# The rounds of two threshold searches on VectorE: a loop with a register, or written out

**Profiler page.** One profiled execution on the slowest core, in us unless ns is written; L12 is line 12 of the kernel. 1 busy time (PEld: TensorE's weight loads), 2 busy tenths in 40 slices (PEclk: granted clock), 3 DMA queues, 4 the chain that ended last, 5 costly groups with the idle time before them and its releaser, 6 DMA issues.

```text
span 1736.4 us, 25026 instructions
## 1 busy us (share of the span) xinstructions
PE 1496.4 (86%) x10173; PEld 1158.0 (67%) x10173; DVE 1126.3 (65%) x1954; ACT 802.9 (46%) x1237; POOL 124.0 (7%) x124
## 2 busy tenths in 40 slices
PE   6998696999940038899999999999999999999998
PEld 6843485864730037767968778687786867867877
DVE  6758898526999999656465564655646556565662
ACT  5746641347888072444444443434434343444220
POOL 6810010010100002000000000000000000000001
PEclk9998898999975559899999999999999999999999
DMA  9620000520010025025154251543515436196000
GB/s 326 224 76 1 0 1 35 176 81 1 0 32 0 0 103 201 19 49 109 29 107 78 57 101 29 107 78 57 105 30 107 71 65 104 32 203 151 0 7 26
DMA packets 275693, 129.31 MB, mean 74 GB/s; under 512 B 249550, under 2 KB 261312, under 8 KB 275580
## 3 DMA queue, kind: packets, MB, share of 16 engines
q1 hardware_dynamic: 275580, 127.73, 31.4%
HBM read 42.69 MB, written 23.73 MB: 38 GB/s over the span
## 4 chain that ended last, share of the span: by engine, by line
PE 69%; DVE 12%; ACT 9%; issue 7%; DMA 2%; SPq 1%; DVEq 0%; POOLq 0%; POOL 0%; ACTq 0%
PE psum L794 29%; PE psum L860 17%; PE psum L602 9%; ACT psum L1019 6%; PE psum L702 5%; PE psum L608 4%; DVE slot_p L1481 2%; DVE small L1484 2%; PE psum L677 2%; PE psum L710 1%; DVE slot_a L1537 1%; DMA slot_b<-in_adj 1%; PE psum L662 1%; DVE slot_p L1425 1%; PE psum L750 1%
## 5 line engine op out<-in xcount | busy, mean ns | idle before, releaser
L860 PE MATMUL psum<-slot_h,slot_p 128*128 128x256 f16 (+2 forms) x2904 | 330.5, 272 | 1.2 <-DMA slot_p<-slot_r 0.8
L794 PE MATMUL psum<-slot_k,slot_v 128*128 128x512 f16 (+2 forms) x1584 | 318.0, 355 | 12.8 <-DVE slot_b L1787 6.9
L860 PEld LDWEIGHTS psum<-slot_h,slot_p 128*128 128x128 f16 (+2 forms) x2904 | 286.1, 99 | 36.0 <-DVE slot_x L1796 1.0
L794 PEld LDWEIGHTS psum<-slot_k,slot_v 128*128 128x128 f16 (+1 forms) x1584 | 156.9, 100 | 156.3 <-DVE slot_b L1787 8.3
L1208 ACT ACTIVATE psum<-psum,small 128x1354 f32<-128x1354 f32 (+1 forms) x88 | 120.1, 1365 | 271.5 <-DVE small L1772 271.5
L1425 DVE SCALAR_TENSOR_TENSOR slot_p<-slot_b,small 128x1354 f32<-128x1354 f32 x126 | 201.1, 1661 | 2.7 <-DVE small L1416 2.5
L1019 ACT ACTIVATE psum<-slot_b,small 128x1354 f32<-128x1354 f32 (+1 forms) x122 | 168.4, 1380 | 38.7 <-DVEq L1420 38.7
L794 PE MATMUL psum<-slot_t,slot_b 128*128 128x170 f16 x2304 | 176.5, 238 | 2.5 <-DVE slot_t L1740 2.5
L794 PEld LDWEIGHTS psum<-slot_t,slot_b 128*128 128x128 f16 x2304 | 173.9, 98 | 3.2 <-DVE slot_t L1740 2.8
L1768 DVE CUSTOM_DVE_ANT_0 psum<-psum,slot_a 128x1354 f32<-128x1354 f32 (+1 forms) x88 | 138.3, 1571 | 37.1 <-PE psum L794 37.0
L729 PE MATMUL psum<-ident,small 128*1 128x128 f32 x2 | 0.6, 323 | 132.9 <-DVE small L1522 132.9
(11 more groups left out here) (228 smaller groups left out, 2345.8 us busy)
## 6 DMA issues: line engine op xcount, KB each, us to landing
slot_a<-bias SPq DMA_DIRECT2D x10, 677.0 KB
slot_b<-adj_transposed SPq DMA_DIRECT2D x10, 677.0 KB, 4.8
slot_b<-weight_parts SPq DMA_DIRECT2D x12, 512.0 KB, 4.7
slot_b<-in_adj SPq DMA_DIRECT2D x2, 2708.0 KB, 13.5
bias<-slot_u SPq DMA_DIRECT2D x8, 677.0 KB, 5.8
adj_transposed<-slot_a SPq DMA_DIRECT2D x2, 2560.0 KB
weight_parts<-slot_k SPq DMA_DIRECT2D x12, 256.0 KB, 2.7
weight_parts<-slot_r SPq DMA_DIRECT2D x12, 256.0 KB, 2.2
```

The lines of the kernel that those rows point to most:

```text
L794: last = nc.tensor.matmul(dst, lhs(pl), rhs(pr), start=(first and n == 0 and m == 0), stop=(final and n == len(pieces) - 1 and m == len(PA ...
L860: last = nc.tensor.matmul(dst, pT2[n % 2][0:ROWS[k], part, k, 0:ROWS[i]], vw[0:ROWS[k], other, k, :], start=(part == HI and k == 0 and oth ...
```

**Timings so far.**

| what | before |
|---|---|
| median of 3 runs | 1737.13 us (1735.78 to 1737.19) |
| profiled execution | 1738.17 us, span 1736.4 us |
| TensorE matmul (PE) busy | 1496.4 us, 86% |
| VectorE (DVE) busy | 1126.3 us, 65%, 1954 instructions |
| ScalarE (ACT) busy | 802.9 us, 46% |
| tile passes of the searches on VectorE (L1425) | 126, 201.1 us in all |
| passes of ScalarE for the searches (L1019) | 122, 168.4 us in all |
| chain that ended last | PE 69%, DVE 12%, ACT 9%, issue 7% |

**Reference program.**

```python
logits = Q @ W2 @ K.T / TAU
idx = jnp.argsort(-logits, axis=1)
vals = jnp.take_along_axis(logits, idx, axis=1)
csum = jnp.cumsum(jax.nn.softmax(vals, axis=1), axis=1)
k_i = jnp.sum(csum < P_NUC, axis=1) + 1          # P_NUC = 0.9
...
masked = jnp.where(keep, logits, -jnp.inf)
return jax.nn.softmax(masked, axis=1)
...
for s in range(STEPS):
    A = _adj_from_feats(Xa, W1, W2, W3)
    Xf = Rf @ Xf
    Xb = Rb @ Xb
    Xa = A @ Xa
    Z = Z + (Xf @ U1[s] + Xb @ U2[s] + Xa @ U3[s])
```

**Change tried.** The Python function that emits the rounds no longer opens a hardware loop: Python repeats the body 7 or 10 times, the slices of `ratios` and the values that the semaphores are waited for are constants, and the loop's register is gone. The operations of a round, their shapes and their order, and which waits stand ahead of them, stay the same; the test `mine < T`, true in both steps, is dropped.

```diff
--- before.py
+++ after.py
@@ -1404,47 +1404,43 @@
                     nc.vector.tensor_scalar(neg_top[0:r, t:t + 1], top[0:r, t:t + 1], -1.0, None,
                                             ALU.mult).then_inc(s_top, 1)
 
-            def halve(s, count, mine, done):
-
-
-
-
-                per = mine + 4 + (2 if mine < T else 0)
-                with dve.Fori(0, count) as i:
-                    base = i * per
-                    n = 0
-                    nc.vector.tensor_tensor(cand, low, ratios[:, bass.ds(i * T, T)], ALU.mult).then_inc(done, 1)
+            def halve(s, done):
+
+                mine = MINE[s]
+                hers = slice(mine, T)
+                n = 0
+                for i in range(FAST[s]):
+                    nc.vector.tensor_tensor(cand, low, ratios[:, i * T:(i + 1) * T], ALU.mult).then_inc(done, 1)
                     n += 1
-                    dve.wait_ge(done, base + n)
-                    if mine < T:
-                        dve.sem_inc(s_cand[s], 1)
+                    dve.wait_ge(done, n)
+                    dve.sem_inc(s_cand[s], 1)
                     for t in range(mine):
                         r = ROWS[t]
                         if t >= 2:
-                            dve.wait_ge(done, base + (n + t - 1))
+                            dve.wait_ge(done, n + t - 1)
                         nc.vector.scalar_tensor_tensor(
                             out=(junk, junk_a)[t % 2][0:r, :], in0=rows_b[0:r, t, :], scalar=cand[0:r, t:t + 1],
                             in1=rows_b[0:r, t, :], op0=ALU.is_gt, op1=ALU.mult,
                             accum_out=mass[0:r, t:t + 1]).then_inc(done, 1)
                     n += mine
-                    if mine < T:
-
-
-                        hers = slice(mine, T)
-                        dve.wait_ge(s_excess[s], i * (2 * (T - mine)) + 2 * (T - mine))
-                        nc.vector.scalar_tensor_tensor(out=signs[:, hers], in0=signs[:, hers], scalar=float(N),
-                                                       in1=cand[:, hers], op0=ALU.add, op1=ALU.mult).then_inc(done, 1)
-                        dve.wait_ge(done, base + (n + 1))
-                        nc.vector.scalar_tensor_tensor(out=mass[:, hers], in0=signs[:, hers], scalar=-0.5,
-                                                       in1=excess[:, hers], op0=ALU.mult, op1=ALU.add).then_inc(done, 1)
-                        n += 2
-                    dve.wait_ge(done, base + n)
+                    dve.wait_ge(s_excess[s], (i + 1) * 2 * (T - mine))
+                    nc.vector.scalar_tensor_tensor(out=signs[:, hers], in0=signs[:, hers], scalar=float(N),
+                                                   in1=cand[:, hers], op0=ALU.add, op1=ALU.mult).then_inc(done, 1)
+                    n += 1
+                    dve.wait_ge(done, n)
+                    nc.vector.scalar_tensor_tensor(out=mass[:, hers], in0=signs[:, hers], scalar=-0.5,
+                                                   in1=excess[:, hers], op0=ALU.mult, op1=ALU.add).then_inc(done, 1)
+                    n += 1
+                    dve.wait_ge(done, n)
                     nc.vector.tensor_tensor(good, mass, target, ALU.is_ge).then_inc(done, 1)
-                    dve.wait_ge(done, base + (n + 1))
+                    n += 1
+                    dve.wait_ge(done, n)
                     nc.vector.tensor_tensor(good, good, cand, ALU.mult).then_inc(done, 1)
-                    dve.wait_ge(done, base + (n + 2))
+                    n += 1
+                    dve.wait_ge(done, n)
                     nc.vector.tensor_tensor(low, low, good, ALU.max).then_inc(done, 1)
-                    dve.wait_ge(done, base + (n + 3))
+                    n += 1
+                    dve.wait_ge(done, n)
 
             def halve_on(s, tiles, done):
 
@@ -1603,7 +1599,7 @@
                 hers = slice(MINE[s], T)
                 link(nc.vector.tensor_tensor(target[:, hers], goal[:, hers], total[:, hers], ALU.subtract))
                 dve.wait_ge(s_ratio, sum(FAST[:s + 1]))
-                halve(s, FAST[s], MINE[s], s_halve[s])
+                halve(s, s_halve[s])
                 then = chain_of(s_cut[s])
                 then(nc.vector.scalar_tensor_tensor(
                     out=cand, in0=low, scalar=1 + 2e-5, in1=ratios[:, (FAST[s] - 1) * T:FAST[s] * T],
```

**Estimate beforehand.** Two threshold searches, serial rounds through VectorE and then ScalarE, not TensorE, were taken as bound; 1737.1 - 7.7 = 1729.4 us, a few tenths more from loop exits, so 1729.2 us expected, 8 in 10 between 1726.5 and 1732.0.

**After the run.** Change in run time: -0.45%.

The kernel with the rounds written out takes 1729.99 us (median of 6 runs, 1725.65 to 1730.68) against 1737.16 us before (6 runs, 1735.53 to 1738.71). The ratio is 0.9955 with a 95% interval of 0.9943 to 0.9968, that is 5.6 to 9.9 us less, 7.2 us by the medians.

What follows compares the result with a forecast made beforehand.

Steps and rivals of the forecast that it cites:

- Main cause: Between two rounds of both searches: VectorE idles 0.55 us on the loop's step, 8.3 us in all at 15 edges.
- That the edges lie on the path: Both threshold searches: each round is a serial circle and everything waits on the result, so both savings reach the end.
- The sum: Edges of both searches: 8.3 us idle falls to 15 x 0.04 = 0.6 us, so 7.7 us go.
- The two exits from the loop: Ends of the two searches: leaving the loops may give a few tenths of a us more.
- Branch and register as one: Round's edge: 0.55 us against 0.04 us inside a round, the difference put on the loop's branch and its register.
- The way it could have failed: Longer straight code delivered late, stalling 0.6 us or more at each of 15 edges: gain lost, to 1738 us.
- The other half of that warning: A later jump over the conditional blocks lands worse, named as the alternative way to lose the gain, to 1738 us.

**Why the prediction was right.**

It forecast 1729.2 us, within 1726.5 to 1732.0 us, and 1729.99 us was measured, against 1737.16 us before.

- **Main cause.** In the loop VectorE stood idle for 0.55 us at each of the 15 edges between two rounds, 8.3 us in all; written out, it is 0.03 us. With all addresses and awaited values constant and only an empty loop put back at each edge, the idle time was 8.2 us again and the kernel took 1736.89 us, the time of before. The control flow of the loop is the main cost. That the two sizes are all but equal is partly chance, since the empty loop makes two passes at an edge and works out no address.
- **That the edges lie on the path.** It was argued from the chain that the first search is bound by VectorE's own passes and the second by ScalarE, which waits to be released, so that both would pass on every edge. Both did: with only the first search written out the kernel took 1734.42 us, with only the second 1732.81 us, 2.9 and 4.5 us less than the 1737.29 us of before in the same comparison. They add up to 7.4 us; the whole change gave 7.2 us. In one round, the fifth of the first search, the reading was not right: there VectorE waited 2.8 us for ScalarE, which stood behind TensorE's products, before and after. That wait too began with the round's candidates, and the round became 0.52 us shorter like the others (17.11 to 16.59 us).
- **The sum.** 15 edges x 0.51 us = 7.7 us was forecast. Rounds of the second search went from 13.18 and 13.20 us to 12.66 us, 0.52 to 0.54 us, as forecast. The two exits from the loop were put down as a few tenths, and the two entries were not in the sum; they are 0.18 us at each of two exits (idle of 0.21 us against 0.03 us) and about 0.23 us at each of two entries (the wait for the first ratios was 2.42 and 3.53 us, and is 2.20 and 3.29 us), 0.8 us together. That makes 8.6 us, and the two searches are 8.5 us shorter in the traces. The medians of whole runs differ by less, 7.2 us, with an interval of 5.6 to 9.9 us that holds both; whether 1.3 us are given back downstream is not shown. That the median fell within 0.8 us of the forecast is so partly luck: the loop's ends were put too low, and the whole runs gained less than the searches did in the traces.
- **Branch and register as one.** The prediction laid the gap on the loop's branch and its register without dividing it. With three or five rounds in a trip, and all addresses in the loop still computed, the kernel took 1730.51 us; an edge without a jump idled 0.17 us and one with a jump about 0.6 us. So the computed address accounts for about 0.14 us of the 0.52 us, and the jump with the counter's step for the other 0.38 us. An edge in the trace of before divides the same way: 0.37 us from the counter's step to the register step, 0.25 us of it behind the jump in no listed instruction, and 0.14 us from there to the multiplication.
- **The way it could have failed.** Straight code that comes late, 0.6 us or more an edge, did not happen: no edge of the written-out rounds idles more than 0.04 us. The other half of that warning, that a later jump, the one behind the first search over conditional blocks that are not needed, might land worse, did not happen in this change: that jump cost 2.85 us before and 2.94 us after. It cost 0.55 us with three or five rounds in a trip, so it can change.

The Trainium skill, page Advanced Engine Details and Errata, section Control Flow Timing, gives about 108 ns for a compare-and-branch. The trace does not agree: it lists the compare-and-branch of this loop with 50 to 76 ns, and the jump edge costs 0.38 us beyond the computed address, so the price to count with is the idle time at the edge.

**What to carry to other kernels.**

Where a loop's body ends in a chain of small dependent operations, as here, nothing hides the jump back, and each trip paid about half a microsecond on that chain; count edges times the idle time that the profile shows ahead of the first operation of a trip. Where the body can't be written out in full, several rounds in a trip take more than half of it away: three or five rounds a trip left 3.6 of 8.3 us. Waits on register values inside the body cost nothing that the traces show, not even between the small operations, which follow each other after 0.04 us in the loop and written out alike; a computed address in the chain of small operations cost about 0.14 us.

**What the runs showed beside that.**

A jump far ahead cost much more here than a jump back, and not the same in every kernel. After the first search's cut, VectorE jumps over conditional blocks that are not needed. In the chain of waits of the kernel with three or five rounds in a trip, that jump and the first kept tile are:

```profile
288.70 0.06 DVEq L1628
288.76 0.55 issue
289.31 1.65 DVE slot_b L1674 x2
```

and in the kernel after:

```profile
287.97 0.07 DVEq L1614
288.05 2.94 issue
290.98 1.65 DVE slot_b L1660 x2
```

0.55 against 2.94 us, with the operations the same. The DMA traffic inside that gap, 288.0 to 291.0 us of the kernel after, is one packet of the instruction queue:

```profile
q14 instruction: 1, 0.01, 1.1%
```

The kernel before has one such packet in its gap of 2.85 us as well, and so have the other three kernels run here, in gaps of 2.94 to 3.12 us. The kernel with the short gap has none in it; there the packet starts at 289.90 us, when VectorE is already at work. The records do not say for which engine a packet of this queue is. The Trainium skill, page Runtime: NRT & Kernel Launch, section Instruction fetch mechanics, says that a taken branch whose target is not at hand forces a fetch by DMA before execution goes on; these traces agree as far as they go, with 2.3 to 2.4 us between the short gap and those of the kernels before and after. That the place of the code alone does it is not shown: no run changed only that. What is shown is that two versions of this kernel can differ by over 2 us at this jump, a third of what this change is worth.
